# Four graph layers on one core: edges counted inside the attention passes, sweeps inside the neighbour products

## The diff under test

- The edges are sorted before the edge pass, whose gathers and matmuls wait for the keys (`KEYS_KEPT`, kept in bf16); `place_steps`, which makes banks and places out of them, runs ahead of the first attention pass.
- There is one chain of `PAIRS` = 299 pairs in banks 6 and 7. The pairs are spread over the 2 x 104 groups of both attention passes, two half slots a group, at most one pair in each.
- ACT evicts a pair, waits for its own eviction and issues the two stores itself; before, SyncE did that.
- The attention's turned weights no longer lie in banks 2 and 3 but go through bank 1 and are copied by ACT to SBUF; the sums move from banks 4 to 7 to banks 2 to 5.
- All 196 sweeps move behind the attention, between the conversions of the products, with four input buffers instead of two; their loads and stores share SyncE's queue with the loads of the counts.
- The products use chunks of 384 targets, loaded two ahead, the first ones before the last norm has ended.

```diff
-WIDTHS = [512] * 6 + [128]
+WIDTHS = [384] * 8 + [128]
...
+HALF_SLOTS = 2 * len(GAT) * NG
+def pairs_at(n, q, part):
+    u = 2 * (n * NG + q) + part
+    return [p for p in range(PAIRS) if p * HALF_SLOTS // PAIRS == u] if 0 <= q < NG else []
...
+def sweeps_after(n, part, parts):
+    done = sum(SWEEP_WORK[:n]) * parts + SWEEP_WORK[n] * part
+    ends = [SWEEPS * at // (sum(SWEEP_WORK) * parts) for at in (done, done + SWEEP_WORK[n])]
+    return range(*ends)
...
+            def move_sweeps(n):
...
+                if n + 2 < (NBG if n < NBG else SWEEPS):
+                    load_sweep(n + 2)
+                if n % NBG >= 2:
+                    store_sweep(n - 2)
...
@@ attention_rows, SyncE
-                    if g < NBG:
-                        load_sweep(n * NBG + g)
-                    if 2 <= g < NBG + 2:
-                        store_sweep(n * NBG + g - 2)
...
@@ load_counts, SyncE
+                sp.wait_ge(accumulated, sums_before("gat2") + G * NG)
+                load_chunk(0)
+                sp.wait_ge(x_ready, 2 * NPACK)
+                load_chunk(1)
+                for k, c, n in chunks():
+                    for part in range(HIGH // 2):
+                        for v in sweeps_after(n, part, HIGH // 2):
+                            move_sweeps(v)
+                    if n + 2 < 3 * NCHUNK:
+                        for by in range(2):
+                            sp.wait_ge(slice_ready[by], converted(n + 1, by))
+                        load_chunk(n + 2)
...
@@ before the edge pass
             pool.wait_ge(src_loaded, 16)
+            pool.wait_ge(windows_by_dve, KEYS_KEPT)
             gather_blocks("mlp", pre_ready, 0, LAG)
...
             pe.wait_ge(read_by["dve"], fills_read(FIRST_FILL["flag"], "dve"))
+            place_windows()
+            pe.wait_ge(windows_by_dve, KEYS_KEPT)
...
@@ attention_pass, TensorE
+            def count_pairs(pairs):
...
+                    if p:
+                        pe.wait_ge(pair_read, p)
+                    for i in range(2):
+                        step = 2 * p + i
+                        pe.wait_ge(cells_marked, step + 1)
+                        pe.wait_ge(lows_marked, step + 1)
+                        pe.matmul(cells(banks[i]), nothing, cell_no, start=True, stop=False, skip_group_check=True)
+                        mm = pe.matmul(cells(banks[2 + i]), low_marks[:, step % KEYS, :], cell_marks[step % KEYS],
+                                       start=False, stop=False, skip_group_check=True)
+                    mm.then_inc(pair_built, 1)
...
+                    count_pairs(pairs_at(n, q - 1, 0))
                     if q >= WEIGH:
                         sum_weighted(q - WEIGH)
+                    count_pairs(pairs_at(n, q - 1, 1))
...
@@ attention_pass, ACT
+                def read_pairs(pairs):
+                    for p in pairs:
+                        act.wait_ge(pair_built, p + 1)
+                        if p >= STAGED:
+                            act.wait_ge(staged_out[p % STAGED], staged_before(p))
+                        act.activation(staged[:, p % STAGED, :, :], ps[:, BUILD_BANK:BUILD_BANK + 2, 0:CELLS], ACT.Copy)\
+                           .then_inc(pair_read, 1)
...
+                        act.wait_ge(pair_read, p + 1)
+                        for odd in range(2):
+                            act.dma_start(adjacency[bass.ds(places[odd], 1), :, :].rearrange("o p e -> p (o e)"),
+                                          staged[:, p % STAGED, odd, :]).then_inc(staged_out[p % STAGED], 16)
...
+                        copy_weights(x)
+                    read_pairs(pairs_at(n, q - 1, 0))
                     if MARK <= q < NG + MARK:
                         mark_nodes_of(k, q - MARK)
+                    read_pairs(pairs_at(n, q - 1, 1))
...
@@ attention_pass, DVE
                     if q + 1 < NG:
                         mark_nodes(q + 1)
-                    if q < NBG:
-                        sweep(n * NBG + q)
+                    mark_pairs(pairs_at(n, q, 0) + pairs_at(n, q, 1))
...
@@ the products, DVE
-            mark_cells()
-            join_chains()
...
             for k, c, n in chunks():
                 for hi in range(1, HIGH, 2):
                     convert(n, hi)
...
+                    for v in sweeps_after(n, hi // 2, HIGH // 2):
+                        sweep(v)
```

More of the change, by code:

```diff
@@ L55 @@
 SLICES = 7
-assert BUILD == 2 * HALF and MEET % 2 == 0 and 0 < BUILD - MEET <= MEET and (BUILD - MEET) % 2 == 0
+assert BUILD == 2 * HALF == 2 * PAIRS
 assert NW * SPAN == NODES and sum(WIDTHS) == HIGH * P and CELLS <= S and CELLS // 2 <= 256
@@ L297, in own_part @@
             return flat[0:parts, at:at + n]
[L299 to L304, removed]
+        sources, targets = (edges_f[0:CH, k].rearrange("p c e -> p (c e)") for k in range(2))
+        low_part, low_over, high_part = (y_and_h[0:CH, NT * D + 512 * n:NT * D + 512 * (n + 1)] for n in range(1, 4))
+        window_ends = y_and_h[0:CH, NT * D + 2048:NT * D + 2048 + NW - 1]
         window_below = own_part(18256, NCH * (NW - 1), CH).rearrange("p (c t) -> p c t", c=NCH)
@@ L307, in program @@
         window_keys = part_of_big(19682, 2)
+        kept = work[:, 6144:6144 + 2 * BUILD].bitcast(BF16).rearrange("p (k s) -> p k s", k=4)
+        kept_keys = [kept[:, n, :] for n in range(2)]
+        kept_rows = [kept[0:1, n, :] for n in range(2, 4)]
+        cell_key, low_key = (xT[:, n * BUILD:(n + 1) * BUILD] for n in range(2))
+        bank_i = xT[0:1, 2 * BUILD:2 * BUILD + 4 * PAIRS].bitcast(I32)
+        place_i = xT[0:1, 2 * BUILD + 4 * PAIRS:2 * BUILD + 6 * PAIRS].bitcast(I32)
+        consts_at = 2 * BUILD + 6 * PAIRS
+        cell_no = xT[:, consts_at:consts_at + CELLS // 2].bitcast(BF16)
+        low_no = xT[:, consts_at + 200:consts_at + 200 + P // 2].bitcast(BF16)
+        nothing = xT[:, consts_at + 264:consts_at + 264 + P // 2].bitcast(BF16)
+        weight_cols = work[:, 3584:4096].rearrange("p (b e) -> p b e", b=2)
+        marks_end = GAT_RING_AT + GAT_RING * ROW["gat1"] + 256 * MARKS
+        cell_marks = [part_of_big(marks_end + q * CELLS // 2, CELLS // 2).bitcast(BF16) for q in range(6)]
+        cell_marks += [w_sb[:, 2112 + q * CELLS // 2:2112 + (q + 1) * CELLS // 2].bitcast(BF16) for q in range(2)]
+        assert len(cell_marks) == KEYS and marks_end + 6 * CELLS // 2 <= 6 * NODES and consts_at + 328 <= NODES
         window_moved = part_of_big(9984, 2 * BUILD).rearrange("p (h s) -> p h s", h=2)
@@ L317, in program @@
[L317 to L330, removed]
+        chunk_no = part_of_big(15366, NCH)
@@ new lines, in program @@
+        odd_even, alternating = chain[:, 56:58], chain[:, 58:59]
+        staged = w_sb[:, 0:400 * STAGED].bitcast(U16).rearrange("p (q k e) -> p q k e", q=STAGED, k=2)
+        low_marks = w_sb[:, 1600:1600 + KEYS * P // 2].bitcast(BF16).rearrange("p (q e) -> p q e", q=KEYS)
+        counts_in = [buf.bitcast(U16).rearrange("p (w e) -> p w e", w=WIDTHS[0] // SPAN)
+                     for buf in (work[:, 0:4800], big_and_early[:, 5 * NODES:5 * NODES + 4800])]
+        counts_f = [work[:, 4800 + 384 * q:5184 + 384 * q] for q in range(6)]
@@ L333, in program @@
                   "sage2": xT[:, 2048:3072].rearrange("p (b n) -> p b n", b=2)}
-        assert len(counts_f) == SLICES and EARLY >= 6400 - NODES
+        assert len(counts_f) == SLICES and EARLY + NODES >= 4800 + 1536 + 384 and 400 * STAGED <= 1600
         inv_cols = big[:, 2, :]
@@ L337, in program @@
         last_rows = y_and_h[:, NT * D:2 * NT * D].rearrange("p (t f) -> p t f", t=NT)
-        sweep_in = groups_in(w_sb[:, 0:2 * G * P])
-        sweep_out = groups_in(w_sb[:, 2 * G * P:4 * G * P])
+        sweep_in = groups_in(w_sb[:, 0:4 * G * P])
+        late = big_and_early[:, 5 * NODES + 4800:6 * NODES + EARLY]
+        sweep_out = groups_in(late[:, 0:2 * G * P])
         sweep_borders = [w_sb[:, 4 * G * P + 256 * b:4 * G * P + 256 * b + 256].bitcast(BF16) for b in range(2)]
+        sweep_borders += [late[:, 2 * G * P + 256 * b:2 * G * P + 256 * b + 256].bitcast(BF16) for b in range(2)]
         assert W_AT["att1"] >= 5 * G * P
@@ L443, in program @@
         borders_made, borders_stored = sem("borders_made"), sem("borders_stored")
-        sweep_loaded = [sem("sweep_loaded0"), sem("sweep_loaded1")]
+        sweep_loaded = [sem(f"sweep_loaded{q}") for q in range(4)]
         sweep_stored = [sem("sweep_stored0"), sem("sweep_stored1")]
@@ L499, in pre, with sums_bank @@
             return ps[:, 2 * b:2 * b + 2, :].rearrange("p a n -> p (a n)").rearrange("p (g f) -> p g f", g=G)
-        def sums_bank(g, j, width):
-            return ps[:, 4 + 2 * (g % 2) + j // 2, (j % 2) * 256:(j % 2) * 256 + width]
+        def sums_bank(first, g, j, width):
+            return ps[:, first + 2 * (g % 2) + j // 2, (j % 2) * 256:(j % 2) * 256 + width]
         base = {k: NG * n for n, k in enumerate(PASSES)}
@@ L610, in store_sweep @@
```

(225 more changed lines are left out.)

270 lines of the change are left out of this document (47 added, 223 removed).

## What the kernel has to compute

```python
def sage_conv(h, Ws, Wn, b):
    agg = jax.ops.segment_sum(h[edge_src], edge_dst, num_segments=n)
    h_neigh = agg * inv_deg
    return h @ Ws + h_neigh @ Wn + b
# three times with relu; then, in the pool:
m = node_feats[src] + edge_feats
mx = jax.ops.segment_max(m, dst, num_segments=n)
ex = jnp.exp(m - mx[dst])
```

## Baseline

| | us |
|---|---|
| median of 3 runs | 3654.17 (3653.41 to 3660.13) |
| the profiled execution, its own time | 3656.58 |
| its span in the trace | 3654.7 |
| PE busy | 2391.6 (65%) |
| DVE busy | 2257.3 (62%) |
| ACT busy | 1621.9 (44%) |
| POOL busy | 1622.4 (44%) |

### One profiled run, no edit

One profiled execution on the slowest core, in us unless ns is written; L12 is line 12 of the kernel. 1 busy time (PEld: TensorE's weight loads), 2 busy tenths in 40 slices (PEclk: granted clock), 3 DMA queues, 4 the chain that ended last, 5 costly groups with the idle time before them and its releaser, 6 DMA issues.

```text
span 3654.7 us, 44760 instructions
## 1 busy us (share of the span) xinstructions
PE 2391.6 (65%) x9865; PEld 1648.7 (45%) x9865; DVE 2257.3 (62%) x6047; ACT 1621.9 (44%) x3304; POOL 1622.4 (44%) x1620
## 2 busy tenths in 40 slices
PE   6777778344444423444453777789999995666666
PEld 4665665234444323344342333335544543555554
DVE  5888885567777756787667666621111226666668
ACT  2887886334433232433322666633211234444443
POOL 4777760477777357777730000000000004777770
PEclk9999999655555555555556999989999997888886
DMA  6555550577777266777710545453321334555550
GB/s 205 154 160 155 161 143 11 140 194 201 205 198 203 51 169 176 201 196 206 198 36 14 163 162 164 161 157 92 98 72 45 108 117 112 148 148 151 150 147 26
DMA packets 675621, 511.58 MB, mean 140 GB/s; under 512 B 66405, under 2 KB 641758, under 8 KB 675024
## 3 DMA queue, kind: packets, MB, share of 16 engines
q1 hardware_dynamic: 614422, 370.87, 34.6%
q0 software_dynamic: 57904, 132.57, 14.5%
q10 hardware_dynamic: 3052, 5.38, 0.5%
HBM read 385.39 MB, written 123.19 MB: 139 GB/s over the span
## 4 chain that ended last, share of the span: by engine, by line
PE 28%; POOL 27%; DVE 16%; issue 14%; SPq 8%; DMA 3%; DVEq 2%; ACT 1%; POOLq 0%; ACTq 0%
POOL big L725 16%; PE ps L1116 15%; POOL y_and_h L739 11%; SPq L649 6%; PE ps L856 5%; DVE y_and_h L1589 3%; DVE big L1561 3%; DVE ps L1581 2%; PE ps L792 1%; SPq L644 1%; DMA big<-table_gat,big 1%; PE ps L778 1%; DVEq L494 1%; PE ps L955 1%; DVE w_sb L1759 1%
## 5 line engine op out<-in xcount | busy, mean ns | idle before, releaser
L725 POOL DMA_INDIRECT big<-table_gat,big x832 | 854.3, 1027 | 480.8 <-issue 247.8
L739 POOL DMA_INDIRECT y_and_h<-table_pool,src_block x391 | 396.5, 1014 | 1309.6 <-DMA table_pool<-x_sb 1190.7
L1561 DVE TENSOR_TENSOR big<-big,ps 128x257 f32 (+3 forms) x1664 | 590.8, 355 | 226.3 <-issue 22.4
L955 PE MATMUL ps<-y_and_h,work 128*128 128x136 f32 (+1 forms) x1664 | 437.0, 443 | 413.1 <-DVE y_and_h L1840 393.1
L955 PEld LDWEIGHTS ps<-y_and_h,work 128*128 128x128 f32 x1664 | 373.6, 325 | 443.1 <-DVE y_and_h L1840 442.9
L712 POOL DMA_INDIRECT big<-table_mlp,src_block x391 | 370.9, 948 | 158.8 <-issue 117.6
L1304 ACT ACTIVATE work<-iota,dst_rel 128x128 f32<-128x128 f32 x936 | 296.0, 387 | 68.8 <-PE ps L955 68.8
L1326 ACT ACTIVATE y_and_h<-y_and_h 128x128 f32<-128x128 f32 (+1 forms) x26 | 8.0, 309 | 670.9 <-DVE y_and_h L1817 670.9
L1367 ACT ACTIVATE work<-ps 128x800 uint16<-128x800 f32 x298 | 244.5, 836 | 136.3 <-DMA adjacency<-work 84.3
L856 PE MATMUL ps<-w_sb,work 128*128 128x256 f32 x832 | 210.9, 398 | 127.7 <-DVE y_and_h L1589 116.9
L1147 PE MATMUL ps<-big,y_and_h 128*128 x624 | 203.1, 483 | 129.5 <-DVE big L2210 128.3
(11 more groups left out here) (349 smaller groups left out, 4394.9 us busy)
## 6 DMA issues: line engine op xcount, KB each, us to landing
adjacency<-work SPq DMA_DIRECT2D x598, 100.0 KB, 1.7
work<-adjacency SPq DMA_DIRECT2D x9, 3200.0 KB, 11.9
big<-adjacency SPq DMA_DIRECT2D x9, 3200.0 KB, 11.9
work<-in_ea_blocks SPq DMA_DIRECT2D x416, 64.0 KB
work<-rel_rows SPq DMA_DIRECT2D x208, 128.0 KB
w_sb<-in_ea_blocks SPq DMA_DIRECT2D x97, 256.0 KB, 3.0
w_sb<-border_dram SPq DMA_DIRECT2D x194, 128.0 KB, 3.9
prefix_blocks<-w_sb SPq DMA_DIRECT2D x97, 256.0 KB
```

Of the source, the lines that this page charges most:

```text
L725: pool.indirect_dma_start(ring[:, step % GAT_RING, :], None, table[k], bass.IndirectOffsetOnAxis(src_idx[:, step:step + 1], 0))\
L739: pool.indirect_dma_start(pool_rows[q][:, i, :], None, table["pool"], bass.IndirectOffsetOnAxis(src_block[:, block:block + 1], 0)).then_in ...
L955: mm = pe.matmul(sums_bank(g, j, width), onehot_of(k, g)[:, j, :], weighted[:, g % 2, j, 0:width], start=True, stop=True)
L1561: dve.tensor_tensor(to, to, bank_of(j), ALU.add).then_inc(accumulated, 1)
```

## Expected

Gathers were taken to set most of the attention passes, PE and then the transfer engines the products. Sum: 3654 - 400 (counting) + 10 (sorting) + 50 (attention) + 95 (products) = 3409 us, say 3410; range 3320 to 3530 us.

## Measured

The kernel now needs 4.6% less time.

The changed kernel takes 3487.2 us (median of 4, 3483.0 to 3492.3) against 3654.5 us (4 runs): a ratio of 0.954, 95% interval 0.9523 to 0.9556, 167 us faster. The forecast was 3410 us, range 3320 to 3530.

What follows compares the result with a forecast made beforehand.

Steps and rivals of the forecast that it cites:

- The counting stretch and the first load go: Between attention and products: 387 us of counting alone and 13 us until the first counts are loaded both vanish, -400 us.
- Sorting moves at no cost: Sorting's chain, now ahead of the edge pass, is neutral; its second half ahead of the first attention pass adds 10 us.
- The attention passes get 25 us longer each: Gathers set most of a pass and engines have room, but in-order queues and pair evictions cost +25 us each, +50 in all.
- GpSimd's idle time: In the attention passes, GpSimd issues a gather in 1027 ns and idles 480.8/832 ns between gathers.
- The products get 95 us longer, because the sweeps' transfers fill the engines: In the products, sweeps and counts need 655 us of engines in a 633 us stretch; at 0.9 that is 728 us, +95.
- The path that it named: In the products, DVE waits in order for a late sweep, its conversions come late and PE stalls; within the +95 us.
- The estimate of 465 us of transfers in a stretch of 633: In the products, about 225000 sweep packets at 33 ns each take 465 us of all transfer engines.

## Afterwards

### Why the prediction was right on the whole, and where its steps missed

The main cause of the gain: counting edges had 387 us of its own, and the first load of counts 13 us more. In the attention passes the same 299 pairs cost little, since GpSimd's gathers (832 of 1016 ns, with about 0.3 us between them: 4 x 1.3 x 104 = about 550 us a pass) set most of a pass and the other engines had room. With the counting's marks, matmuls and evictions left out and only its stores kept, the kernel was 27 us faster (one run). So all but some 27 of the 400 us were won there; what the stores alone cost was not tested. The longer products took 217 us back, and the whole kernel gained 167.

Point by point:

- *The counting stretch and the first load go, -400 us.* Right: from the last norm to the first product there were 400 us, and there are none.
- *Sorting moves at no cost, +10 us for its second half.* Too small. The first gather starts at 110.1 us instead of 36.3, because gathers and matmuls now wait for the keys behind the whole setup and two slot searches, and the first attention table is written 64 us later. The second half is 14 us on DVE (737.8 to 752.1 us) at the start of the first pass. The stretch from the last attention sum to the first product, without counting and load, gave back 52 us (93 to 41). Net +26 us.
- *The attention passes get 25 us longer each.* Wrong in sign. Without the 14 us of the sorting's second half, the first went from 628 to 635 us, the second, to its last sum, from 604 to 581: together -16 us where +50 was forecast. The price of the counting itself was in the right order: with its marks, matmuls and evictions left out, the passes took 16 and 11 us less. What the step put at nothing is the gain from the work that left the passes, 98 sweeps each and the first steps of the sorting in the second: with neither these nor the counting's work, the second pass took 570 us against 604. The trace shows where the time went: within a pass GpSimd goes from one gather to the next after 0.3 us, never later, so the length of a pass follows that of its gathers. The 416 gathers of the second pass were busy for 431.9 us before, 409.6 after and 398.9 with the counting's work left out, those of the first for 422.4, 435.4 and 424.3. What makes a gather longer or shorter (the scans, the transfers, the counting) no run separates. The gain needs no higher granted clock: it was 0.51 before, 0.72 after, and 0.53 without the counting's work, where the passes were shortest. The prediction also read GpSimd's idle time wrongly, as 480.8/832 = 0.58 us between gathers: 227.8 us of it are two waits for a table, and 0.3 us are left.
- *The products get 95 us longer, because the sweeps' transfers fill the engines.* This step failed, in its mechanism and by 122 us in its size. The path that it named was there (a sweep is late, DVE's conversions behind it are late, PE stalls), but full engines are not what made the sweeps late. The products got 217 us longer with the engines at a share of only 0.74. With four output buffers instead of two and the same transfers, the whole kernel took 3285.3 us, the products 682 us, and the share rose to 0.92. The two buffers are what cost: the scan may start only when the store of two scans before has landed, 4.0 us (median) after it is issued, and the store is issued behind two loads in the same queue. DVE's next conversion stands behind the scan, so PE ran dry: it waited 161 us in all for DVE's conversions. With four buffers this was 20 us. The idle PE also got a lower clock (0.91, with four buffers 0.98) and was busy for 691 us instead of 640 with the same matmuls; these 51 us and the 140 us of waits are the 191 us that four buffers gave back. With two buffers and a quarter of the bytes the products took 778 us, so bytes lengthen the landing, but 122 of the 217 us stayed. How much of the round trip comes from the store's place behind the loads, among them loads of 2.4 MB of counts in the same queue, was not tested by itself.

The estimate of 465 us of transfers in a stretch of 633 was in itself close: together with the counts it made 655 us of engines, and the trace shows 0.74 x 874 = 647 us. Wrong was to turn a sum of busy time into a time without asking how many transfers may be in flight. The Trainium skill ("DMA: Bandwidth & Descriptors", section "Anatomy of one DMA — SWDGE (gpsimd) path") gives a DMA a fixed cost of about 2.0 us beside its bytes, most of it the confirmation that the last byte has landed. These stores are of another queue, yet this case agrees in kind: the fastest of 256 KB landed 2.3 us after its issue, and with a quarter of the bytes the fastest, at 1.5 us, was under the 2.0 us, but the median was still 2.8.

The errors, +16 us (sorting), -66 (attention) and +122 (products), add to +72; with the forecast of 3409 us that is 3481, the profiled span. That the range held is in part luck: two errors went opposite ways, and without the unforeseen 66 us of the attention passes the time would have been some 3550 us, beyond 3530.

### What to carry to other kernels

Before a load-compute-store loop is moved beside another stage, work out its round trip (compute, issue, landing) over the number of buffers, not only its bytes; an output buffer is held until its store has landed. Compare this with how often the other stage lets a step in. Here a scan, the issues behind it and the landing of its store took 6.6 us (2299.38 to 2305.99 us of the trace) before the scan after the next began, so 3.3 us a scan with two buffers. Spread evenly over 656 us, 196 scans would just have fitted. But they stand only between the conversions, and the matmuls that use these take some 540 us at full clock (an estimate: 1800 matmuls, some of them narrower, at 19.35/60 = 0.32 us, as 60 of them in a row took 19.35 us with four output buffers), which asks for a scan every 2.7 us. If the loop shares an in-order engine with work that feeds the bottleneck, each such wait is passed on.

And a stage set by one engine's chain can take in the work of the others: 387 us of matmuls, evictions and marks went into two gather-bound passes for 27 us.

### What the runs showed that was not expected

- The 16 engines can be kept busy: with four buffers they stood at a share of 0.92 over 683 us, moving 273 GB/s, mostly in transfers of 128 KB, 256 KB and 2.4 MB, and PE was at a clock of 0.98.
- Cutting the sweeps' transfers to a quarter of their bytes saved 1.2 us of a 4.0 us landing and 110 us of the kernel (one run); two more output buffers with all the bytes saved 202 us.
- PE's granted clock in the attention passes follows its work: 0.51 before, 0.72 with the counting's matmuls between the others, 0.53 with them left out, and the passes were not longer for it: without the counting's work they took 16 and 11 us less, which is what the counting costs.
- The same 416 gathers kept GpSimd busy for 398.9 to 435.4 us a pass, depending on what ran beside them, and the passes followed.
